# An output summed in place, with stores and loads merged to pairs of chunks

**Trace summary.** How to read it: one execution, slowest core, us unless ns; L and a number is a source line. 1 busy time by engine, 2 the same in 40 slices (tenths; PEclk the granted TensorE clock), 3 DMA queues, 4 the chain that set the end, 5 groups by cost and what they waited for, 6 DMA issues and landing times.

```text
span 29528.2 us, 402161 instructions
## 1 busy us (share of the span) xinstructions
PE 23462.2 (79%) x127364; PEld 17419.2 (59%) x127364; DVE 20250.6 (69%) x20972; ACT 18013.5 (61%) x26304; POOL 15035.0 (51%) x6866
## 2 busy tenths in 40 slices
PE   7787777877778777787777877778777787777877
PEld 5565655656556565565655656556565565655656
DVE  7666676666766767667676666766667666676666
ACT  6566665666656666566665666656666566665666
POOL 5445554455544555445554455544555445554455
PEclk9898988989889898898988989889888899888998
DMA  0111101111011110111101111011110111101111
GB/s 19 34 23 33 22 22 33 23 33 22 22 33 23 33 22 22 33 23 33 24 20 33 23 33 25 19 33 25 32 26 18 33 25 32 28 18 32 25 32 28
DMA packets 993843, 795.78 MB, mean 27 GB/s; under 512 B 78642, under 2 KB 869330, under 8 KB 992564
## 3 DMA queue, kind: packets, MB, share of 16 engines
q1 hardware_dynamic: 992628, 780.08, 12.1%
HBM read 138.57 MB, written 134.22 MB: 9 GB/s over the span
## 4 chain that ended last, share of the span: by engine, by line
PE 43%; DVE 26%; issue 14%; ACT 9%; SPq 3%; POOL 2%; DMA 2%; DVEq 1%; ACTq 0%; POOLq 0%
DVE parts L931 9%; PE ps L902 7%; PE ps L920 6%; PE ps L1103 5%; DVE ps L491 3%; DVE arena L541 3%; PE ps L335 2%; PE ps L1127 2%; PE ps L1016 2%; PE ps L1018 2%; PE ps L1106 2%; PE ps L1027 2%; PE ps L1110 2%; PE ps L366 2%; SPq L1313 1%
## 5 line engine op out<-in xcount | busy, mean ns | idle before, releaser
L979 POOL TENSOR_TENSOR arena<-arena 128x1152 f32<-128x1152 f32 x2080 | 6799.5, 3274 | 736.3 <-ACT arena L967 664.4
L555 POOL TENSOR_TENSOR arena<-arena 128x1024 f32<-128x1024 f32 x2048 | 3973.0, 1973 | 5570.6 <-DVE arena L524 3861.8
L967 ACT ACTIVATE arena<-ps 128x1152 f32<-128x1152 f32 x2080 | 4801.0, 2308 | 1084.1 <-PE ps L920 1084.1
L1280 POOL TENSOR_TENSOR parts<-arena,vectors 64x520 fp32r<-64x520 f32 x2048 | 2884.2, 1408 | 4395.2 <-ACT parts L1164 4287.0
L931 DVE TENSOR_REDUCE parts<-ps 128x128 fp32r<-128x1152 f32 x2080 | 2824.2, 1358 | 1060.1 <-PE ps L902 1056.0
L938 DVE TENSOR_REDUCE arena<-arena 128x128 f32<-128x1152 f32 x2080 | 2813.7, 1353 | 311.4 <-ACT arena L967 277.6
L1103 PE MATMUL ps<-parts,w_conv 128*128 128x512 f32 x9216 | 2622.4, 430 | 268.0 <-DVE parts L1224 268.0
L902 PE MATMUL ps<-parts 128*128 128x128 f32 x18720 | 2500.1, 281 | 297.4 <-ACT parts L952 297.4
L902 PEld LDWEIGHTS ps<-parts 128*128 128x128 f32 x18720 | 2499.6, 201 | 373.1 <-ACT parts L952 300.2
L911 PE MATMUL ps<-tables,arena 128*128 128x128 f32 x18720 | 2478.8, 278 | 119.4 <-POOL arena L979 119.4
L1103 PEld LDWEIGHTS ps<-parts,w_conv 128*128 128x128 f32 x9216 | 1762.6, 195 | 1210.9 <-DVE parts L1224 573.0
(11 more groups left out here) (175 smaller groups left out, 48173.7 us busy)
## 6 DMA issues: line engine op xcount, KB each, us to landing
arena<-arena SPq DMA_DIRECT2D x2048, 128.0 KB, 2.5
x_chan<-x_dram SPq DMA_DIRECT2D x512, 256.0 KB, 3.9
out_dram<-arena SPq DMA_DIRECT2D x1024, 128.0 KB, 2.6
arena<-arena SPq DMA_DIRECT2D x384, 152.0 KB
arena<-arena SPq DMA_DIRECT2D x128, 384.0 KB, 7.0
arena<-arena SPq DMA_DIRECT2D x384, 108.0 KB, 2.7
arena<-arena SPq DMA_DIRECT2D x64, 512.0 KB, 5.1
arena<-arena SPq DMA_DIRECT2D x64, 480.0 KB, 7.1
```

The lines of the kernel that those rows point to most:

```text
L555: pool.tensor_tensor(pv[:, r], pb[:, r].unsqueeze(4).broadcast_to(shape), v[:, r].unsqueeze(2).broadcast_to(shape), ALU.mult).then_inc(s_p ...
L967: act.activation(EE[q % 2].rearrange("p (n b t) -> p b t n", b=3, t=3), logits(q), ACT.Exp).then_inc(s_filt_exp, 1)
L979: pool.tensor_tensor(d, e, win, ALU.mult).then_inc(s_filt_products, 1)
L1280: pool.tensor_tensor(lay3(XW2[mu % 2], XPW)[part_], x_rows, vec_of("unit")[part_].unsqueeze(2).broadcast_to([C, 4, XPW]), ALU.mult).then_i ...
```

**Starting point.**

| | before |
|---|---|
| device time, median of 3 | 29530.07 us |
| lowest and highest | 29529.71 and 29530.98 us |
| profiled execution, its own time | 29529.95 us |
| its span in the profile | 29528.2 us |
| granted TensorE clock, mean | 0.904 |
| PE busy | 23462.2 us, 79% |
| VectorE (DVE) busy | 20250.6 us, 69% |
| ScalarE (ACT) busy | 18013.5 us, 61% |
| GpSimd (POOL) busy | 15035.0 us, 51% |
| chain that ended last, by engine | PE 43%, DVE 26%, issue 14%, ACT 9%, SyncE's queue 3%, DMA 2% |

**Reference program.**

```python
x = x + fft_out                       # the residual, kept on the chip
...
y = hardswish(dwconv3(conv1x1(xn2, ffn1_w), ffn_dw_w))
s = jnp.mean(y, axis=(2, 3), keepdims=True)
s = jax.nn.relu(conv1x1(s, se1_w, se1_b))
s = hardsigmoid(conv1x1(s, se2_w, se2_b))
y = y * s
y = conv1x1(y, ffn2_w, ffn2_b)
return x + y
```

**Change tried.** VectorE writes the sum back over the residual in `XC` and the four buffers `OB` go. Nothing is stored until two chunks are summed; then one transfer stores both chunks and both halves (512 KB). A load of the next image takes both halves in one transfer too (512 KB). As the sum lies in `XC` until its store has read it, the load of a pair waits for the store of this pair; it is issued after the store of the next pair. A count of 16 on a semaphore is one landed transfer.

```diff
-        OB = [area(i * CH, CH) for i in range(4)]
...
-                    pe.wait_ge(s_x_loaded[0], (im + 1) * (XFIRST * 32))
+                    pe.wait_ge(s_x_loaded[0], (im + 1) * (XFIRST * 16))
...
-                    pe.wait_ge(s_x_loaded[1], (im + 1) * ((NCH // 2 - XFIRST) * 32))
+                    pe.wait_ge(s_x_loaded[1], (im + 1) * ((NCH // 2 - XFIRST) * 16))
...
-            def add_out(k, u, j=0):
+            def add_out(k, u):
+                out_ = XC[:, bass.ds(k * CH, CH)]
                 dve.wait_ge(s_projected, im * NCH + k + 1)
-                if not isinstance(k, int):
-                    dve.wait_ge(s_written[u], (im * (NCH // 4) + j) * 32)
-                dve.scalar_tensor_tensor(out=OB[u], in0=bank(2 + u), scalar=vec_of("ob"),
-                                         in1=XC[:, bass.ds(k * CH, CH)], op0=ALU.add, op1=ALU.add).then_inc(s_out_ready, 1)
+                dve.scalar_tensor_tensor(out=out_, in0=bank(2 + u), scalar=vec_of("ob"),
+                                         in1=out_, op0=ALU.add, op1=ALU.add).then_inc(s_out_ready, 1)
...
-            def store(k, u):
-                sp.wait_ge(s_out_ready, im * NCH + k + 1)
-                for h in range(2):
-                    sp.dma_start(xo[bass.ds(im, 1), h, :, bass.ds(k * CH, CH)].squeeze(0),
-                                 OB[u][h * C:(h + 1) * C]).then_inc(s_written[u], 16)
-            for u in range(4):
-                store(u, u)
-                if more and u % 2:
-                    x_load(sp, im + 1, u // 2, 0)
-            with sp.Fori(1, NCH // 4 - 1) as k4:
-                for u in range(4):
-                    store(k4 * 4 + u, u)
-                    if more and u % 2:
-                        x_load(sp, im + 1, k4 * 2 + u // 2, 1)
-            for u in range(4):
-                store(NCH - 4 + u, u)
-            for u in range(4):
-                sp.wait_ge(s_written[u], (im + 1) * (NCH * 8))
+            def store(j):
+                sp.wait_ge(s_out_ready, im * NCH + 2 * j + 2)
+                cols = slice(j * 2 * CH, (j + 1) * 2 * CH)
+                sp.dma_start(halves(out)[bass.ds(im, 1), :, :, cols].squeeze(0), by_half(XC[:, cols])).then_inc(s_written[j % 4], 16)
+
+            def refill(j):
+                sp.wait_ge(s_written[j % 4], im * 32 + (j // 4 + 1) * 16)
+                x_load(sp, im + 1, j, 0 if j < XFIRST else 1)
+            store(0)
+            for j in range(1, NCH // 2):
+                store(j)
+                if more:
+                    refill(j - 1)
             if more:
-                x_load(sp, im + 1, NCH // 2 - 2, 1)
-                x_load(sp, im + 1, NCH // 2 - 1, 1)
+                refill(NCH // 2 - 1)
...
         def x_load(sp, im, j, group):
-            for h in range(2):
-                sp.dma_start(XC[h * C:(h + 1) * C, bass.ds(j * 2 * CH, 2 * CH)],
-                             xi[bass.ds(im, 1), h, :, bass.ds(j * 2 * CH, 2 * CH)].squeeze(0)).then_inc(s_x_loaded[group], 16)
+            cols = bass.ds(j * 2 * CH, 2 * CH)
+            sp.dma_start(by_half(XC[:, cols]), halves(x)[bass.ds(im, 1), :, :, cols].squeeze(0)).then_inc(s_x_loaded[group], 16)
```

More of the change, by code:

```diff
@@ L1268, in f_dve @@
                 for u in range(4):
-                    add_out(k4 * 4 + u, u, k4)
+                    add_out(k4 * 4 + u, u)
         def f_pool(pool, im):
@@ L1308, in f_sync @@
                                          lay3(XNE[u % 2][h * C:(h + 1) * C], W)).then_inc(s_rows_moved[u], 16)
-            xo = out.rearrange("b c (s h) w -> b s c (h w)", s=2)
-            def store(k, u):
-                sp.wait_ge(s_out_ready, im * NCH + k + 1)
-                for h in range(2):
-                    sp.dma_start(xo[bass.ds(im, 1), h, :, bass.ds(k * CH, CH)].squeeze(0),
-                                 OB[u][h * C:(h + 1) * C]).then_inc(s_written[u], 16)
-            for u in range(4):
-                store(u, u)
-                if more and u % 2:
-                    x_load(sp, im + 1, u // 2, 0)
@@ L1332, in build @@
-        xi = x.rearrange("b c (s h) w -> b s c (h w)", s=2)
+            def store(j):
[5 more added lines that the diff above has]
+                x_load(sp, im + 1, j, 0 if j < XFIRST else 1)
@@ L1334, in x_load, with halves, by_half @@
+            store(0)
[3 more added lines that the diff above has]
+                    refill(j - 1)
+            if more:
+                refill(NCH // 2 - 1)
+        def halves(a):
+            return a.rearrange("b c (s h) w -> b s c (h w)", s=2)
+        def by_half(a):
+            return a
         def x_load(sp, im, j, group):
-            for h in range(2):
-                sp.dma_start(XC[h * C:(h + 1) * C, bass.ds(j * 2 * CH, 2 * CH)],
-                             xi[bass.ds(im, 1), h, :, bass.ds(j * 2 * CH, 2 * CH)].squeeze(0)).then_inc(s_x_loaded[group], 16)
+            cols = bass.ds(j * 2 * CH, 2 * CH)
+            sp.dma_start(by_half(XC[:, cols]), halves(x)[bass.ds(im, 1), :, :, cols].squeeze(0)).then_inc(s_x_loaded[group], 16)
@@ L1396, in _ @@
             for u in range(4):
-                sp.wait_ge(s_written[u], n_img * NCH * 8)
+                sp.wait_ge(s_written[u], n_img * 32)
         @block.gpsimd
```

**Effect.** Run time went up by 9.2%.

The changed kernel takes 32251.6 us (median of 4 runs, 32207.7 to 32288.0) where the kernel before takes 29530.1 us: a ratio of 1.0921, 95% interval 1.0907 to 1.0935. It is 9.2% slower; the forecast was 1.3% faster. VectorE's and ScalarE's busy times are those of before (20253.7 and 18011.6 us): no work was added, only waiting.

The account below looks back on a forecast made before the run. SyncE's transfer issues were taken to bound each image's end, holding VectorE through the four output buffers. Saving 12 us at 31 image changes and some 4 us in the last image makes 376 us: 29155 us, range 29080 to 29255.

Parts of the forecast that it names:

- TensorE's pace: End of each image: with no add waiting for a store, the projection's 64 matmuls take about 16.5 us, ending at about 946.5.
- the 250 GB/s that the busy slices reach: Change of image: stores and loads were taken to move at 250 GB/s, read from the busy slices before the change.
- The 2.6 MB of traffic: Next image's start: two pairs needed for centring land after about 2.6 MB, at about 949, just in time for 950.
- All 8.4 MB: Change of image: all transfers take 34 us, to about 972, well before the next image's fifth chunk needs them.
- about 0.52 us, whether it carries 128 or 256 KB: SyncE's time to issue one transfer; about 0.73 us with bookkeeping, 35 us for an image's 48 issues before the change.
- The strongest way to be slower: Waiting for each store serializes store and load at 8 us a pair; fifth chunk stalls, 29650 us; chance of slower 0.03.
- The rest of the sum: VectorE starts the next image at about 956 instead of 967.8: 31 times 12 us, plus some 4 us last, 376 us.
- The 16 issues that the forecast also counted on: SyncE, each image: the change was to leave 16 transfer issues of 48.

**Why the prediction was wrong.**

Main cause of the measured outcome: the merged transfers, 2 halves by 64 channels in DRAM, run on 2 of the 16 DMA engines. The trace shows 53 GB/s and a busy share of 12% in the change of image, so its 8.39 MB take 158 us, and the same rate where there are only loads (first image) and only stores (last image). With the two halves in separate transfers, and the rest of the change kept, the rate was 228 to 337 GB/s in the full slices and the kernel took 29118.1 us instead of 32251.6. With one transfer for the same bytes, but described as 128 rows at one stride in DRAM, it took 29126.8 us; described as 4 x 32 rows, the share was 25.6%, the rate 105 GB/s and the time 29823.1 us. The packets under 512 B in the trace, one for each engine by this account, are 2 for a transfer in the changed kernel, 4 with 4 x 32 rows and 16 with 128 rows. So it is the outermost size of the DRAM side, not the size of the transfer, the bytes that it touches or its waits.

The Trainium skill has this rule in DMA: Bandwidth & Descriptors, "Why a DMA increments its semaphore by 16 and not by 1": a transfer gets the largest number of engines, up to 16, that divides the outermost size (other than 1) of both its sides. The on-chip side is 128, the DRAM side 2, and 4 in the last variant; the shares of 12.0% and 25.6% agree with 2 and 4 engines of 16.

Point by point:

- The projection at the end of an image was to run at "TensorE's pace", with no add waiting for a store: right. The adds no longer wait for stores. In the changed kernel the projection's 64 matmuls ran in 15.44 us without a stop, where about 16.5 us were forecast.
- The merged stores and loads were to move "at the 250 GB/s that the busy slices reach" in the trace of before: this is the step that failed. That rate belonged to transfers of 64 channels; it was carried over to the merged ones as if a transfer's shape did not matter. They ran at 53 GB/s. The 2.6 MB of traffic that ends with the loads for TensorE's first work on the next image (the first centring matmul) were to be there at about 949, some 19 us after the start of the projection (930.27). At 53 GB/s they need 49 us, and that matmul came 57.3 us after the start of the projection (957.57 to 1014.89), after 41.88 us of idle time.
- All 8.4 MB were to take 34 us and be there well before the fifth chunk of the next image, which needs the loads of all the others: failed by the same number. They take 158 us, and TensorE stops a second time, for 58.18 us, at the fifth chunk. With the halves apart they took about 34 us.
- An issue takes SyncE "about 0.52 us, whether it carries 128 or 256 KB": true of the rows it came from, and wrong for the merged transfers of 512 KB, at 9.5 us in the median for a store and 6.5 us for a load.
- The strongest way to be slower was put on the wait of a load for its own store, with 29650 us. That wait did no harm where the engines were all at work: the kernel with the halves in separate transfers has it and is 1.4% faster than before (29118.1 us). The right rival was the engines that a transfer of this shape can use.
- The rest of the sum, 12 us an image and 4 us at the end, 376 us in all, held for a kernel with all the change but the merged halves. There the first centring matmul and VectorE's first operation of the second image began at 949.97 and 956.00, where 950 and 956 were forecast. The starts of the projections are (29093.85 - 930.58)/31 = 908.5 us apart against 921.6 us before, 13.1 us an image, and the last image is 4.6 us shorter: 411 us in all. The 16 issues that the forecast also counted on had no part in that, as this kernel issues 32.

So the in-place sum and the store of two chunks at once are worth some 411 us, and the merging of the halves costs 3133 us on top of that (32251.6 - 29118.1). In the slower kernel, 83.6 us are lost in each of 31 changes of image, 59.3 us in the last image's store and 27.3 us in the first image's load.

**What to carry to other kernels.**

Before two transfers are merged into one, write down the outermost size of both sides as the transfer is given them: here a view with 2 halves in front cut a 128-partition transfer to 2 engines of 16 (53 GB/s), and 64 channels apiece in two transfers brought the rate back to 228 to 337 GB/s. In a trace, look for a stretch where bytes move in every slice but the busy share of the DMA engines stands still at 2/16 or 4/16 (12.0% and 25.6% here): the bandwidth of transfers of another shape does not apply to it. Fewer issues need not be worth anything: once the adds no longer waited for stores, 16 issues an image (29126.8 us, one run) were no faster than 32 (29118.1 us).

**What the runs showed of the hardware that was not expected.**

An issue can hold its queue for far longer than 0.5 us. In the changed kernel the third store of the first image took 5.43 us to issue and most later ones 9.55 us, about the 9.9 us that 512 KB need at 53 GB/s, while the same issues took 0.35 us in the median where the DRAM side was 128 rows. That the issue waits for room behind the two busy engines fits these numbers, but no run tested it by itself.

Transfers of another shape suffer with the merged ones: in the kernel before with its loads alone merged, the stores of 64 channels, which were not touched, landed after 9.7 us in the median instead of 2.6 us, and the kernel took 30511.8 us. That a store waits for the part of it that lies behind a load on the two engines fits this, but no run tested it by itself. And per engine the rate is alike at 2 and at 4 engines, 26.5 GB/s (53/2) and 26.3 GB/s (105/4); with all 16 the best slice, 348 GB/s, is 21.8 GB/s each.
